# Edge counts kept as integer bytes that TensorE reads as small fp8 numbers

**Trace summary.** How to read it: one execution, slowest core, us unless ns; L and a number is a source line. 1 busy time by engine, 2 the same in 40 slices (tenths; PEclk the granted TensorE clock), 3 DMA queues, 4 the chain that set the end, 5 groups by cost and what they waited for, 6 DMA issues and landing times.

```text
span 7406.4 us, 135699 instructions
## 1 busy us (share of the span) xinstructions
PE 5256.3 (71%) x44143; PEld 4328.7 (58%) x44180; DVE 2415.6 (33%) x4635; ACT 1581.7 (21%) x3471; POOL 3318.4 (45%) x3299
## 2 busy tenths in 40 slices
PE   4444434777766789755555665656389999999998
PEld 3222212444333579544444454444389999999998
DVE  6110016999877521422222222222231111111112
ACT  3322220246676200311111211111000000000000
POOL 3777777777766000177777377777600000000000
PEclk8666665889888899866666766566599999999999
DMA  8222217334435236333333633333356666666665
GB/s 295 64 66 63 60 58 79 85 102 111 110 104 96 100 117 208 119 82 74 82 74 82 131 81 82 74 82 76 42 192 199 199 199 198 198 199 199 199 197 159
DMA packets 532597, 914.46 MB, mean 123 GB/s; under 512 B 223705, under 2 KB 366058, under 8 KB 532254
## 3 DMA queue, kind: packets, MB, share of 16 engines
q1 hardware_dynamic: 285816, 621.27, 27.3%
q0 software_dynamic: 104896, 162.89, 11.3%
q10 hardware_dynamic: 141670, 128.06, 5.6%
HBM read 705.38 MB, written 205.67 MB: 123 GB/s over the span
## 4 chain that ended last, share of the span: by engine, by line
PE 42%; POOL 28%; issue 14%; DVE 7%; DMA 3%; DVEq 3%; SPq 1%; ACT 1%; ACTq 1%; POOLq 0%
PE bank L1479 32%; POOL rows L791 18%; POOL rec_dst L776 10%; PE bank L1324 3%; DMA rows<-relation_table,staged_rows 3%; PE bank L1418 2%; PE bank L1456 2%; DVEq L1924 1%; SPq L587 1%; PE bank L1313 1%; DVE rows L1893 1%; DVE own_term L1926 1%; DVE staged_records L1926 1%; DVE onehot L1883 1%; PE bank L1413 1%
## 5 line engine op out<-in xcount | busy, mean ns | idle before, releaser
L791 POOL DMA_INDIRECT rows<-relation_table,staged_rows x1664 | 1623.6, 976 | 1315.1 <-DMA staged_rows<-table_rows_of_tiles 808.6
L1479 PE MATMUL bank<-own_term,h_transposed 128*128 128x192 f16 x16464 | 1378.9, 247 | 56.1 <-DMA h_transposed<-edge_counts_T 33.4
L1479 PEld LDWEIGHTS bank<-own_term,h_transposed 128*128 128x128 fp8e4 x16464 | 1365.1, 98 | 57.8 <-issue 56.6
L791 POOL DMA_INDIRECT rows<-node_table,records_in x832 | 891.1, 1071 | 351.6 <-issue 239.1
L1479 PE MATMUL bank<-own_term,staged_records 128*128 128x192 f16 x12348 | 1032.4, 246 | 0.0
L1479 PEld LDWEIGHTS bank<-own_term,staged_records 128*128 128x128 fp8e4 x12348 | 1020.0, 98 | 0.0
L776 POOL DMA_INDIRECT rec_dst<-staged_records,staged_record_rows x781 | 785.7, 1006 | 241.2 <-issue 241.2
L1413 PE MATMUL bank<-column_numbers,no_row 128*128 128x384 f16 x416 | 158.7, 481 | 892.3 <-DMA rows<-relation_table,staged_rows 529.0
L2004 DVE TENSOR_TENSOR edge_sums<-edge_sums,bank 128x768 f32 x208 | 198.5, 954 | 1723.0 <-PE bank L1418 1723.0
L1418 PEld LDWEIGHTS bank<-rows,onehot 128*128 128x128 f32 x3328 | 686.1, 311 | 58.9 <-issue 58.8
L1418 PE MATMUL bank<-rows,onehot 128*128 128x96 f32 x3328 | 693.9, 397 | 0.0
(11 more groups left out here) (351 smaller groups left out, 5488.2 us busy)
## 6 DMA issues: line engine op xcount, KB each, us to landing
h_transposed<-edge_counts SPq DMA_DIRECT2D x280, 784.0 KB, 4.2
staged_records<-edge_counts SPq DMA_DIRECT2D x210, 784.0 KB, 4.2
h_transposed<-edge_counts_T SPq DMA_DIRECT2D x56, 784.0 KB, 4.3
rec_dst<-records_in SPq DMA_DIRECT2D x80, 520.0 KB, 7.1
records_in<-rec_dst SPq DMA_DIRECT2D x104, 400.0 KB
edge_counts_T<-staged_records ACTq DMA_DIRECT2D x343, 112.0 KB
staged_records<-edge_counts_T ACTq DMA_DIRECT2D x49, 784.0 KB, 5.4
edge_counts<-staged_records ACTq DMA_DIRECT2D x49, 784.0 KB, 7.2
```

What stands on the lines that cost most here:

```text
L791: pool.indirect_dma_start(out=rows[:, g, j, 0:D], out_offset=None, in_=source, in_offset=at(ap=index(g, j), axis=0)).then_inc(gathered[g], 16)
L1479: last = nc.tensor.matmul(banks[j][:, 0:2 * D], slots[c][:, at:at + P], z[:, c * SB + i, :], start=(c == 0 and i == 0), stop=(c == SG - 1 ...
```

**Old kernel.**

- time, median of 3: 7410.96 us
- span of the profiled execution: 7406.4 us
- TensorE matmul busy: 5256.3 us (71%), 44143 instructions
- VectorE (DVE) busy: 2415.6 us (33%)
- ScalarE (ACT) busy: 1581.7 us (21%)
- GpSimd (POOL) busy: 3318.4 us (45%)
- write of the fp8 cell, 128x896: 314.0 us in 343, 916 ns each
- clearing of the cell, 128x896: 345.6 us in 343, 1008 ns each
- write of a turned piece: 314.9 us in 637, 572 ns each

**Computes.**

```python
# layer 0: messages with edge features, summed at the target
msg = relu(x[src] + edge_attr @ We + be); aggr = segment_sum(msg, dst)
# layer 1, twice: a graph convolution
h = x @ W; out = segment_sum(h[src] * (dinv[src] * dinv[dst])[:, None], dst)
out = out + h * (dinv * dinv)[:, None] + b
# layer 2, twice: per-relation transforms gathered by (etype, src), summed at dst
# layer 3: ten steps of propagation, the other way along the edges
out = segment_sum(out[col] * w[:, None], row) * 0.9 + h * 0.1
```

**Modification.** The cell is no longer cast to fp8: an activation, the maximum of 0 and the count less 0.25, writes it as an unsigned byte. TensorE reads the same byte as fp8 (e4m3), in which the pattern k stands for k/512 as long as k is 16 or less. In the turning, ScalarE's copy multiplies by 512, so `edge_counts` holds ordinary fp8 counts again. In the two convolutions VectorE's addition of the own term becomes one operation that multiplies the sum by 512 and adds.

```diff
+BYTE = 512.0
...
+        below = sb("rounding_offset", [P, 1])
...
-                    nc.scalar.copy(cell_st[g].rearrange("p (b n) -> p b n", n=HALF), cell,
-                                   saturate=False).then_inc(cell_kept, 1)
+                    nc.scalar.activation(cell_st[g].bitcast(U8).rearrange("p (b n) -> p b n", n=HALF), cell, ACT.Relu,
+                                         bias=below[:, 0:1]).then_inc(cell_kept, 1)
...
-                        nc.scalar.copy(turn_out[:, 4 * q * P:4 * q * P + m], banks[4 + q % 3][:, 0:m],
-                                       saturate=False).then_inc(turn_kept, 1)
+                        nc.scalar.activation(turn_out[:, 4 * q * P:4 * q * P + m], banks[4 + q % 3][:, 0:m], ACT.Copy,
+                                             scale=BYTE, saturate=False).then_inc(turn_kept, 1)
...
+            V.memset(below[:, :], -0.25)
...
-                    then(V.tensor_tensor(total, total, own, ALU.add))
+                    then(V.scalar_tensor_tensor(total, total, BYTE, own, ALU.mult, ALU.add))
```

**Effect.** Run time stayed within half a per cent, up by 0.19%.

The changed kernel takes 7423.9 us, the median of 18 runs, where the kernel before takes 7407.39 us in 18 runs beside it. The ratio is 1.0019 with a 95% interval of 1.0012 to 1.0026: 14 us slower, between 9 and 19. The two medians by themselves are 16.5 us apart.

The account below looks back on a forecast made before the run. In the cell stage VectorE was taken as the busiest engine, with ScalarE a second bound in bursts. Of 33 us added ScalarE work, 30 us lay behind the first window and 40%, 12 us, landed: 7423 us, range 7406 to 7440.

Parts of the forecast that it names:

- The price of the write: Cell stage, ScalarE: activation with a bias column instead of a cast, +95 ns for each of 343 cells, 33 us of work.
- The share that lands: Cell stage: first 28 cells add nothing; the other 315 carry 30 us, of which 40%, 12 us, reaches the end.
- TensorE's wait for the clearing: Cell stage: TensorE waits 73.5 us, 70 times, for ScalarE's cell clearing, taken as sign that ScalarE is a second bound.
- The scaled copy of the turned pieces: ScalarE's copy of turned rows, in a stage where GpSimd is busy 1541.86 of 2130 us: no bias column, nothing reaches the end.
- The additions with 512 on VectorE and the small fp8 patterns: Fourteen scaled additions replace additions one for one: 0; TensorE's matmuls keep shape, type and number.
- The rival by which small patterns raise the clock of the convolutions: Two convolutions: higher granted clock saves some 20 us, to 7390; no own chance, 0.10 for faster by over 0.2%.
- The strongest way to be slower: Cell stage: ScalarE paces TensorE in all cells, all 33 us land, 7444 us; 0.38 for slower by over 0.2%.
- the ring of 12 pairs: VectorE's ring in the cell stage; in the strongest slower case it absorbs nothing of the 33 us.

**Why the prediction was right.**

The main cause: the activation that writes each cell's bytes takes its offset from a bias column, and that makes ScalarE slower by 0.09 us for each of the 343 cells of 128x896 counts. In bursts of cells ScalarE paces TensorE, and a part of this time, 14 us of the kernel (ratio 1.0019, 1.0012 to 1.0026), reaches the end. With the cell written by such an activation and nothing else of the change the ratio was 1.0018 (1.0009 to 1.0027). With the whole change but an activation without the bias column it was 1.0000 (0.9991 to 1.0009). With the whole change, column included, but 0.09 us of other ScalarE work taken out of each cell (the note of counts above 16) it was 1.0001 (0.9992 to 1.0010).

- **The price of the write.** Forecast: +95 ns a cell, 33 us of ScalarE work, taken from an activation with a bias at 689 ns and a cast at 595 ns of the same 128x512. Measured: the write went from 916 to 1017 ns in the mean, 34.9 us in all. The clearing behind it went from 1008 to 991 ns, 5.6 us less, which the forecast did not have. In the chain the two together made the period of cells that follow without a pause 0.09 us longer, so the price is right where it counts. The Trainium skill, "ScalarE: Activation LUTs", in its section "What ACT_TABLE_LOAD costs", says that a column operand adds about 93 ns to an activation. The traces agree: 1008 ns in the median with the column, 917 ns for the same bytes without it.
- **The share that lands.** Forecast: the cells of the first 223 us add nothing, and of what the other 315 carry 40% lands, 12 us. The 40% was the one guessed factor. In the first stretch at most one of 28 cells followed the one before without a pause, so leaving them out was right. A long extra copy on ScalarE ahead of each cell's cast raised the period by 0.36 us, and the cell stage (the stretch in which the cells are built) grew by 53 to 58 us. That is what 148 to 161 cells add, 43 to 47% of the 343, or 47 to 51% of the 315 that the forecast counted. At the change's 0.09 us it gives 13 to 15 us; the cell stage grew by 9.3 us in the one trace of the changed kernel and by 13.7 us in that of the kernel with nothing but the cell's write changed. Over this fourfold range of added time the growth was roughly in proportion. The guess was thus near, if a little low, but nothing in the rows of before had fixed it. TensorE's wait for the clearing, 73.5 us, which the forecast used as the sign that ScalarE is a bound, does not measure the share: it was 82.8 us in a kernel that left this stage as it was and 69.9 us in one whose stage was 10.7 us longer.
- **The scaled copy of the turned pieces.** Forecast: nothing reaches the end. Measured with an activation there and no other change: ratio 0.9997 (0.9988 to 1.0006), and a piece of 128x512 went from 595 to 597 ns.
- **The additions with 512 on VectorE and the small fp8 patterns.** Forecast: nothing. From the end of the cell stage to the relation passes, with both convolutions, which read the small patterns, the traces show 679.0 us before and 676.4 after. The matmul's median there stays 246 ns (in the turning, which reads them too, 314 ns), the granted clock between the convolutions' first and last matmuls stays 0.95, and a scaled addition takes 859 ns as the plain one did. The rival by which small patterns raise the clock of the convolutions and save 20 us did not come about.
- **The strongest way to be slower**, all of the added ScalarE time landing, was named at 7444 us. It did not happen: only some 200 of the 343 cells follow one another without a pause on ScalarE, and at 0.09 us each those would carry 18 us. Not all of such time lands either: with the long copy 211 cells follow without a pause, 76 us at 0.36 us each, and the cell stage grew by 53 to 58. What takes up the rest may be VectorE, the other bound of the stage, with the ring of 12 pairs between it and TensorE; no run changed the ring, so this is not shown.

The predicted 7423 us and the measured 7423.9 us agree more closely than the argument deserves, and that part is luck. The forecast was 12 us on top of 7410.96 us, while the kernel before came out at 7407.39 us in 18 runs, so what was added is 14 us by the ratio and 16.5 by the medians. The interval of the ratio alone spans 10 us, and, from 0.12% to 0.26%, it lies on both sides of the 0.2% at which the forecast divided its chances. It gave 0.52 to a time within 0.2% of the one before and 0.38 to a slower one, so the runs don't tell these two apart. And the stated range from 7406 us would have held no change at all as well. The two traces by themselves would have told another story, since 14.5 of the 19.2 us between them lie in the two relation passes, where GpSimd gathers rows. In six profiled executions of different kernels these passes took between 2241.6 and 2260.6 us, and the longest of all belonged to a kernel with no loss in its median.

What stays open: why the clearing is 17 ns shorter when an activation with a column stands ahead of it (991 ns), and not quite so when that activation has no column (996 ns). It is too small to matter here.

**What to carry to other kernels.**

An offset in a column is not free on ScalarE: the same tile of bytes took 917 ns to write with an immediate scale and 1008 ns with the column, and a Relu of 96x512 took 594 ns without a column and 673 with one. So use the column only where no immediate serves. For an engine that is only busy for part of a stage, look at whether its work comes in bursts that another engine waits for; there a longer instruction lands in part, here somewhat under half of what all 343 cells would add. Find that share by lengthening the instruction on purpose and timing the kernel; the sum of waits in the profile did not give it. And cut two traces at the same points of the program before believing where a difference of 0.2% lies, then test the largest piece by itself, because it may be scatter from one execution to the next.

**What the runs showed of the hardware.**

ScalarE's rows overlap by about 0.1 us from one instruction to the next: a copy of 128x11 whose row says 0.21 us made cells that follow without a pause only 0.10 us later, and an accumulator read of 0.22 us, when left out, gave back only 0.09 us (1.87 to 1.78). The longer copy of 469 ns cost 0.36 us. The Trainium skill, in the section "What ACT_TABLE_LOAD costs" of "ScalarE: Activation LUTs", states an overlap of about 93 ns between back-to-back activations. The traces agree: in the median the rows of the two copies, 200 and 458 ns, are about 100 ns longer than the 0.10 and 0.36 us that the copies cost. A bias column of this kind adds nearly as much to the chain as to its own row (905 to 1008 ns in the row, 1.78 to 1.87 us in the period), so no overlap hides it.

TensorE took the small fp8 patterns at the speed of ordinary ones: the 128x192 matmuls of the two convolutions took 246 ns in the median and the granted clock there was 0.95, before and after. The relation passes, 1664 gathers on GpSimd, took 2241.6 to 2260.6 us in six executions of one session and 2303.5 and 2311.4 us in two of another, in which the kernel before was slower too (7465.58 us in place of 7410.35). No run shows why.
